# Layer 0: the second and third capacity search of a turn start at heads 6 and 11 instead of 5 and 10

## The chip, the core and the metric

One core of one Trainium2 chip runs the whole program. The metric is the device time of one execution in microseconds (us), the median of three runs. The engines are named as in the profile: PE is the matrix engine (PEld its weight loads), DVE the vector engine, ACT the scalar engine, POOL the general engine, SP the engine that issues most DMAs. Each has its own instruction stream and runs it in order; they meet at semaphores only.

## The reference, cut to what matters

Four layers on x of 16 x 256 tokens with 128 features: each normalises x and adds an attention and a feed-forward part. The change lies in layer 0, whose feed-forward part picks 2 of 8 experts for each token and then lets each expert keep at most CAP = 1280 of its tokens, those with the highest gates.

```python
xn = _layernorm(x, axis=-1)
x = x + _L0_attn_ref(xn, ...) + _L0_ffn_ref(xn, L0_ffn_Wr, L0_ffn_W1, L0_ffn_W2)   # 8 experts, top 2, capacity factor 1.25
```

So for each expert a threshold on the gate has to be found, above which at most 1280 tokens lie. The kernel finds it bit by bit, 30 bits for all eight experts at once: it sets the next bit in a candidate, counts the gates at or above it, and keeps the bit if the count is at least 1280.

## The kernel before, in words

**Turns and heads.** A layer's attention runs in turns, one for each of the 16 batch rows, with some lead-in and tail. A turn has 16 heads. `turn_steps` writes out the steps of a turn as one list, and each engine walks the same list in order and does its own part of each step: what stands earlier in the list stands earlier in every engine's stream. In layer 0 the turns 2 to 11 are five rounds of a hardware loop whose body holds two turns.

At head h the list has: T (scores of this row by key, PE into pT_, line 634; ACT takes the exponent from there), S (scores of the next row, PE into pS, line 611; DVE takes their maximum, `mx`, line 1411), then at most one or two pieces of the expert feed-forward (X, H, Y: lines 691, 660, 668; for Y DVE copies the token's home and `ysb`, lines 1432 and 1434). At some heads more follows: O (values, line 777) at heads 2, 6, 10, 14; M (maxima turned, line 742, DVE `stk`, line 1418) at heads 2 and 10; J (output turned, line 787, DVE `rden`, `ob`, and at the second also `X`, lines 1506 to 1513) at heads 4 and 5; P (query and key of the row after next, line 720, DVE `qkf`, line 1377, then POOL lines 1008 to 1018) at heads 6 and 7; V (values, line 726, DVE `va`, line 1396) at heads 8 and 9.

**The search.** One search settles one bit and takes five steps at five heads in a row. Step C: PE multiplies the counts with a matrix of ones (line 675, waits for `counted`), DVE makes `addb` from the sums (line 1227). Then four steps c that are DVE's alone: `thr` and `bitf` (1229, 1230); `biti` (1231); `cand` (1237); `cmp_` over 128x256 elements and the count `cnt` (1238, 1239), which signals `counted`. Every c step waits for the one before it. Three searches a turn, ten turns, 30 bits. A step C or c is the last thing at its head.

**The two score banks.** The steps S, M, J, P, V and C of a layer all write pS, which has two banks in layer 0, taken in turn. A use waits (`S_free`) until DVE is through with the use two before it. T and the S behind it are issued as one pair, so a T also waits for the bank of its S.

Of the kernel before, what the change touches and what calls it, by code (L numbers as in the profile page):

```python
# [66 lines left out]
BLOCK_TURNS = {0: range(2, 14), 2: range(1, 14)}  # L67
SCATTERS = {0: {-2: 8, -1: 18, 0: 19, 1: 19}, 2: {-2: 6, -1: 13, 0: 13}}
SEARCH_STEPS, SEARCHES_A_TURN, MARKS_A_SEARCH = 5, 3, 6
SEARCH_TURNS = range(2, 12)  # L70
CAPACITY_TURN = 12

# [18 lines left out]
def blocks_of(layer, n):  # L91

    if layer not in SORTED or n not in BLOCK_TURNS[layer]:
        return 0, 0
    first = BLOCKS_A_TURN[layer] * (n - BLOCK_TURNS[layer][0])
    return first, max(0, min(BLOCKS_A_TURN[layer], BLOCKS[layer] - first))


def feed_forward_plan(layer):


    if layer == 1:
        nh = ny = 8
        need = [min(m + 2, nh - 1) for m in range(ny)]
    else:
        nh, ny = NHC, 1
        need = [NHC - 1]
    pieces, m = [], 0
    for k in range(nh):
        pieces.append(("H", k))  # L110
        if m < ny and k >= need[m] + 1:
            pieces.append(("Y", m))
            m += 1
    pieces += [("Y", mm) for mm in range(m, ny)]
    return pieces, nh, ny, need
# [16 lines left out]
def turn_steps(layer, n):  # L132


    here, ahead, far, behind = (0 <= m < B for m in (n, n + 1, n + 2, n - 1))
    if layer in SORTED:

        nb, pieces = blocks_of(layer, n)[1], []
        for i in range(nb + 2 if nb else 0):
            pieces += [(kind, i - lag) for lag, kind in enumerate("XHY") if 0 <= i - lag < nb]  # L140
    else:
        pieces = feed_forward_plan(layer)[0] if here else []
    if layer == 1:
        when = lambda cond, *steps: list(steps) if cond else []
        added, turned = EARLY[1] + n, GROUPS + EARLY[1] + n - 1
        adds, turns = here and added < GROUPS, here and GROUPS + EARLY[1] <= turned < 2 * GROUPS
        add = lambda part: when(adds, ("m", 4 * added + 2 + part))
        if AHEAD_FROM <= n:
            turned, turns = 2 * GROUPS + n - AHEAD_FROM, True
        chooses = n in CHOICES  # L150
        frame = when(turns, ("q", turned)) + ["F"] + when(behind, ("B", 0)) + when(here, ("Z", 0)) + ["F"] + add(0)
        frame += when(turns, ("x", turned)) + ["F"] * 2 + when(here and behind, ("e", 0)) + when(chooses, ("k", 0))
        frame += when(ahead, ("G", 0)) + add(1) + ["F"]
        frame += when(here, ("N", 0)) + ["F"] + when(turns, ("a", turned)) + ["F"] + add(2) + ["F"]
        frame += when(chooses, ("k", 1)) + ["F"] + when(ahead, ("R", 0)) + ["F"] + when(turns, ("b", turned)) + ["F"]
        frame += add(3) + when(chooses, ("k", 2)) + ["F"] + when(here, ("A", 0))
    else:
        frame = []
        for h in range(H):
            frame += ([("T", h)] if here else []) + ([("S", h ^ 1)] if ahead else []) + ["F"]  # L160
            frame += [("D", h)] if here else []
            if here and h >= LAG + NG - 1 and (h - LAG) % NG == NG - 1:
                frame += [("O", (h - LAG) // NG)]
            if behind:
                frame += {LAG - 1: [("O", NJ - 1)], LAG + 1: [("J", 0)], LAG + 2: [("J", 1)]}.get(h, [])
                if layer == 3:
                    frame += {LAG + 5: [("Q", 0)], LAG + 7: [("W", 0)], H - 1: [("w", 0)]}.get(h, [])
            if here and h == MAXIMA_AT[1]:
                frame += [("M", 1)]
            if far and h - PROJECT_AT in (0, 1):  # L170
                frame += [("P", h - PROJECT_AT)]
            if ahead and h - VALUES_AT in (0, 1):
                frame += [("V", h - VALUES_AT)]
            if ahead and h == MAXIMA_AT[0]:
                frame += [("M", 0)]
            if layer == 0 and n in SEARCH_TURNS and h < SEARCHES_A_TURN * SEARCH_STEPS:

                k, part = divmod(h, SEARCH_STEPS)
                frame += [("c", 10 * k + part) if part else ("C", k)]
            if layer == 0 and n == CAPACITY_TURN:  # L180
                frame += {2: [("u", 0)], 5: [("U", 0)], 8: [("U", 1), ("U", 2)]}.get(h, [])
            if far:
                frame += {PACK_AT: [("K", 0)], SPREAD_AT[0]: [("K", 1)], SPREAD_AT[1]: [("K", 2)]}.get(h, [])
    slots, done, placed, steps = frame.count("F"), 0, 0, []
    for step in frame:
        if step == "F":
            done += 1
            upto = -(-len(pieces) * done // slots) if layer != 1 else min(len(pieces), done)
            steps += pieces[placed:upto]
            placed = max(placed, upto)  # L190
        else:
            steps.append(step)
    steps += pieces[placed:] + ([("E", 0)] if here else [])
    used, out = {}, []
    for kind, k in steps:
        ring = RING.get(kind)
        out.append((kind, k, used.get(ring, 0)))
        used[ring] = used.get(ring, 0) + 1
    return out


def ring_uses(layer, ring, n):
    return sum(RING.get(kind) == ring for kind, _, _ in turn_steps(layer, n))


class Turn:


    def __init__(self, layer, n, loop=None):
        self.layer, self.n, self.loop = layer, n, loop  # L210
        self.steps = turn_steps(layer, n)
        self.par = n % 2
# [93 lines left out]
def build(nc, d, out):  # L306
    ctx = ExitStack()
    with ctx:
# [8 lines left out]
        def sem(name):  # L317
            if name not in sems:
                sems[name] = ctx.enter_context(nc.semaphore(name))
            return sems[name]  # L320
# [187 lines left out]
        def uses_behind_maxima(layer, n):  # L508
            steps = turn_steps(layer, n)
            at = [step[:2] for step in steps].index(("M", 0))  # L510
            return sum(RING.get(kind) == "S" for kind, _, _ in steps[at + 1:])
# [5 lines left out]
        def _(pe):  # L517
# [119 lines left out]
            def take_turn(turn):  # L637
# [4 lines left out]
                for at, (kind, k, local) in enumerate(turn.steps):  # L642
# [29 lines left out]
                    elif kind == "C":  # L672
                        first = SEARCHES_A_TURN * SEARCH_TURNS[0] - 1
                        pe.wait_ge(sem("counted"), PRIMED + turn.count(SEARCHES_A_TURN, k - first))
# [1101 lines left out]
```

How the kernel before makes its waits and increments, by code:

```python
    def wait(self, mark):  # L266
        self.eng.wait_ge(self.sem, mark)
# [248 lines left out]
        @block.tensor  # L516
        def _(pe):
            pe.wait_ge(sem("ld_id"), full["ld_id"])
            def phase_a(l):
                def turned(g):
                    pe.wait_ge(sem("xn_ready"), PRIMED + l * (NT // 4) + g + 1)
                    pe.wait_ge(sem("xts_ready"), PRIMED + l * (NT // 4) + g - 1)
                    for u in range(4):
                        ins = pe.transpose(pS[:, g % 2, u * P:(u + 1) * P], XN[:, 4 * g + u, 0:P], ident[:, :])
                    ins.then_inc(sem("turned"), 1)
# [1 line left out]
                def logits(g):  # L529
                    pe.wait_ge(sem("xts_ready"), PRIMED + l * (NT // 4) + g + 1)
                    pe.wait_ge(sem("logits_copied"), PRIMED + min(l, 3) * (NT // 4) + g - 1)
                    for u in range(4):
                        t = 4 * g + u
                        ins = pe.matmul(pT_[:, g % 2, u * 16:u * 16 + EXPERTS[l]], XT[:, t * P:(t + 1) * P],
                                        wr[l][:, :], start=True, stop=True)
                    ins.then_inc(sem("logits"), 1)
# [7 lines left out]
            def turn_late(l, g):  # L544
                pe.wait_ge(sem("xn_ready"), PRIMED + l * GROUPS + g + 1)
                pe.wait_ge(sem("logits_copied"), PRIMED + l * GROUPS + g)
                for u in range(4):
                    ins = pe.transpose(pT_[:, 1, u * P:(u + 1) * P], XN[:, 4 * g + u, 0:P], ident[:, :])
                ins.then_inc(sem("turned"), 1)
```

## Time and profile before

| | us |
|---|---|
| runs | 1784.44, 1779.46, 1778.70 |
| median | 1779.46 |
| the profiled execution | 1778.93 |
| its span, first to last instruction | 1776.6 |
| PE busy | 1490.2 (84%) |
| DVE busy | 1148.6 (65%) |
| ACT busy | 866.3 (49%) |
| POOL busy | 443.5 (25%) |

Matmuls overlap in the records, so a busy PE is not PE at its peak. The turns with searches, 2 to 11, take about 178 to 518 us of the span.

### The profile page before, as it was taken

What the parts mean: (1) busy time and instruction counts of PE and PEld (TensorE: products, weight loads), DVE (VectorE), ACT (ScalarE), POOL (GpSimd) and SP (SyncE); (2) the same over time, 40 slices, a digit from 0 to 9 for tenths busy, and PEclk for the clock granted to TensorE, in tenths of its full rate; (3) what the DMA queues carried; (4) which work ended last, traced back from release to release, by engine and by line L of the source; (5) the groups of instructions that cost most, each with busy time, mean ns of one, the idle gap of its engine ahead of it and who ended that gap; (6) DMA issues with size and microseconds to landing.
All of it is one profiled execution on the core that took longest, in us unless ns stands there. A gap on an engine that the chain in (4) does not pass through costs nothing.

```text
span 1776.6 us, 40935 instructions
## 1 busy us (share of the span) xinstructions
PE 1490.2 (84%) x11707; PEld 938.9 (53%) x11707; DVE 1148.6 (65%) x3266; ACT 866.3 (49%) x1971; POOL 443.5 (25%) x542
## 2 busy tenths in 40 slices
PE   5356789999998959989996578899999699999997
PEld 4112556666565447778885135455554255555554
DVE  6733566667566747666665556666667577777774
ACT  1012344544444524434442045566665268888887
POOL 3465223223222202222222631122222210000000
PEclk9566799999898969999996589999999789999999
DMA  8341354544443422223320223344442011111110
GB/s 281 109 136 57 102 158 130 179 130 142 146 152 100 122 90 102 96 97 143 143 96 21 98 80 122 114 139 139 139 139 77 21 49 52 50 51 49 47 51 12
DMA packets 127879, 184.82 MB, mean 104 GB/s; under 512 B 14656, under 2 KB 107216, under 8 KB 125344
## 3 DMA queue, kind: packets, MB, share of 16 engines
q1 hardware_dynamic: 94864, 144.54, 25.2%
q10 hardware_dynamic: 26112, 25.17, 4.8%
q0 software_dynamic: 6816, 14.02, 2.2%
q8 instruction: 45, 0.74, 0.2%
q14 instruction: 42, 0.34, 0.1%
HBM read 148.44 MB, written 42.84 MB: 108 GB/s over the span
## 4 chain that ended last, share of the span: by engine, by line
PE 59%; DVE 18%; issue 11%; ACT 4%; DMA 3%; POOL 2%; another core or an unknown queue 1%; DVEq 1%; SPq 1%; ACTq 0%; POOLq 0%
PE pO L777 8%; PE pT_ L634 7%; PE pH L568 6%; PE pH L660 6%; PE pY L668 6%; PE pY L581 5%; DVE mx L1411 4%; PE pS L720 3%; PE pS L742 3%; ACT pex L894 2%; PE pT_ L632 2%; PE pT_ L534 2%; DVE ob L1507 1%; PE pY L589 1%; DMA stk<-packed_qk 1%
## 5 line engine op out<-in xcount | busy, mean ns | idle before, releaser
L894 ACT ACTIVATE pex<-pT_ 128x512 f32<-128x512 f32 (+1 forms) x768 | 427.1, 560 | 479.8 <-PE pT_ L634 292.7
L1411 DVE TENSOR_REDUCE mx<-pS 128x2 f32<-128x512 f32 x512 | 347.5, 689 | 153.3 <-PE pS L611 95.4
L634 PE MATMUL pT_<-stk 32*128 32x256 f16 x1024 | 200.6, 282 | 90.9 <-DMA stk<-packed_qk 30.4
L948 POOL DMA_INDIRECT home_y<-ysb,home x117 | 115.1, 984 | 538.3 <-DVE ysb L1434 280.5
L611 PE MATMUL pS<-stk 32*128 32x256 f16 x1024 | 207.1, 291 | 28.3 <-DVEq L1154 17.6
L777 PE MATMUL pO<-pex,va 128*9 128x256 f32 (+1 forms) x3072 | 201.8, 383 | 2.7 <-ACT pex L894 2.7
L634 PEld LDWEIGHTS pT_<-stk 32*128 32x128 f16 x1024 | 55.3, 93 | 206.0 <-issue 85.7
L887 ACT ACTIVATE wb<-pH,b 128x256 f32<-128x256 f32 x256 | 107.3, 470 | 112.9 <-PE pH L568 112.5
L581 PE MATMUL pY<-wb,w 128*128 128x256 f32 x512 | 130.7, 392 | 11.0 <-DVE wb L1450 11.0
L568 PE MATMUL pH<-XT,w 128*128 128x256 f32 (+1 forms) x512 | 133.1, 388 | 1.0
L660 PE MATMUL pH<-xsT,wb 128*128 128x128 f32 x888 | 133.2, 295 | 0.3 <-ACT xsT L863 0.3
L898 ACT ACTIVATE pT_<-later 128x384 f32<-128x384 f32 x256 | 126.6, 495 | 8.1
L668 PE MATMUL pY<-wb,hbs 128*128 128x128 f32 x888 | 128.5, 288 | 1.5 <-DVE ysb L1436 0.2
L1418 DVE SCALAR_TENSOR_TENSOR stk<-pS,stk 128x512 f16<-128x512 f32 x94 | 65.0, 691 | 94.4 <-PE pS L742 71.9
L660 PEld LDWEIGHTS pH<-xsT,wb 128*128 128x128 f32 x888 | 113.2, 199 | 22.3 <-issue 20.2
L668 PEld LDWEIGHTS pY<-wb,hbs 128*128 128x128 f32 x888 | 107.4, 191 | 25.9 <-issue 21.2
L923 ACT ACTIVATE xts<-pO 128x256 f32<-128x256 f32 x192 | 72.8, 379 | 87.6 <-PE pO L777 76.7
L581 PEld LDWEIGHTS pY<-wb,w 128*128 128x128 f32 x512 | 96.5, 194 | 31.7 <-DVE wb L1450 14.5
L777 PEld LDWEIGHTS pO<-pex,va 128*9 128x9 f32 x3072 | 66.9, 92 | 82.0 <-issue 31.6
L1058 POOL DMA_INDIRECT sorted_x<-XN,slot x96 | 93.0, 968 | 67.8 <-DVEq L1195 32.1
L1016 POOL CAST qk<-qkf 128x512 f16<-128x512 f32 x48 | 29.6, 616 | 312.6 <-DVE qkf L1387 294.6
L568 PEld LDWEIGHTS pH<-XT,w 128*128 128x128 f32 x512 | 96.7, 194 | 19.9 <-ACT wb L887 7.5
(226 smaller groups left out, 2564.0 us busy)
## 6 DMA issues: line engine op xcount, KB each, us to landing
wb<-in_w SPq DMA_DIRECT2D x72, 514.0 KB
stk<-packed_qk ACTq DMA_DIRECT2D x96, 256.0 KB, 2.7
wb<-in_w SPq DMA_DIRECT2D x39, 578.0 KB
packed_qk<-qk SPq DMA_DIRECT2D x144, 128.0 KB, 1.9
wb<-gates_turned SPq DMA_DIRECT2D x8, 2048.0 KB, 7.1
pex<-gates_turned SPq DMA_DIRECT2D x8, 2048.0 KB, 7.0
xsb<-sorted_x SPq DMA_DIRECT2D x111, 64.5 KB, 4.0
sorted_x<-in_c_places SPq DMA_DIRECT2D x4, 1548.0 KB, 15.2
```

The costliest lines, as they stand in the source:

```text
L568: ins = pe.matmul(bank[:, half * T:(half + 1) * T], w, XT[:, bass.ts(turn.row(), T)], start=True, stop=True)
L581: ins = pe.matmul(pY[:, 0:T], w2[1][:, 2 * m + half, :], hb[:, m % 4, half * T:(half + 1) * T], start=False, stop=2 * m + half == 15)
L611: return pe.matmul(bank[:, part * T:(part + 1) * T], stk[rows, side, j, part * P:(part + 1) * P], stk[rows, side, j, T:2 * T], start=True, ...
L634: return pe.matmul(bank[:, part * T:(part + 1) * T], key, stk[rows, side, j, 0:T], start=True, stop=True)
L660: ins = pe.matmul(pH[:, local % 2, f * P:(f + 1) * P], wb[:, place_, f * P:(f + 1) * P], xsT[:, ring, :], start=True, stop=True)
L668: ins = pe.matmul(pY[:, 0:P], hbs[:, ring, f * P:(f + 1) * P], wb[:, place_, FF + f * P:FF + (f + 1) * P], start=(f == 0), stop=(f == NF - 1))
L777: ins = pe.matmul(pO[32 * g:32 * g + DH + 1, q0:T], va[:, par ^ back, kc, h, :], pex[:, h % 8, kc * T:kc * T + T - q0], start=(kc == 0), s ...
L887: ins = act.activation(hb[:, k % 4, half * T:(half + 1) * T], bank[:, half * T:(half + 1) * T], ACT.Relu, bias=b1[1][:, 2 * k + half:2 * k ...
L894: ins = act.activation(pex[:, k % 8, 0:n], bank[:, 0:n], ACT.Exp)
L898: ins = act.activation(bank[:, 0:n], later[:, :], ACT.Copy)
L948: pool.indirect_dma_start(YH, bass.IndirectOffsetOnAxis(ap=home[:, place_:place_ + 1], axis=0), ysb[:, place_, :], None).then_inc(sem(f"ho ...
L1411: ins = dve.tensor_reduce(mx[:, :, j, col], bank.rearrange("p (c n) -> p c n", c=2), AX.X, ALU.max)
```

## The change

The heads at which the searches of a turn start become a table: 0, 6 and 11, where they were 0, 5 and 10. The five steps of a search still stand at five heads in a row. So the second search moves by one head, from 5 to 9 to 6 to 10, the third from 10 to 14 to 11 to 15, and the head without a step is now 5 instead of 15. No instruction is added, removed or resized.

```diff
+SEARCH_HEADS = (0, 6, 11)
...
-            if layer == 0 and n in SEARCH_TURNS and h < SEARCHES_A_TURN * SEARCH_STEPS:
-
-                k, part = divmod(h, SEARCH_STEPS)
-                frame += [("c", 10 * k + part) if part else ("C", k)]
+            if layer == 0 and n in SEARCH_TURNS:
+                for k, head in enumerate(SEARCH_HEADS):
+                    if h == head:
+                        frame += [("C", k)]
+                    elif head < h < head + SEARCH_STEPS:
+                        frame += [("c", 10 * k + h - head)]
```

Line numbers of the changed kernel are three higher from there on. The engines ACT, POOL and SP have the same rows in the same order as before; PE and DVE change.

PE, the first turn of the loop, from J of head 5 to the pair T, S of head 7, before. `xts` marks the product of J, `cnt` that of C, `wq` that of P; `pT_` and `pS` from `stk` are the pair of a head:

```order
L787 MATMUL pS<-ident,xts 128x128 x4
...
L675 MATMUL pS<-cnt,onesm 128x8
...
L634 MATMUL pT_<-stk 128x256
L611 MATMUL pS<-stk 128x256
...
L660 MATMUL pH<-xsT,wb 128x128 x4
...
L777 MATMUL pO<-pex,va 9x256 x8
...
L720 MATMUL pS<-XT,wq 128x256 x2
```

The same place in the change:

```order
L790 MATMUL pS<-ident,xts 128x128 x4
...
L637 MATMUL pT_<-stk 128x256
L614 MATMUL pS<-stk 128x256
...
L663 MATMUL pH<-xsT,wb 128x128 x4
...
L780 MATMUL pO<-pex,va 9x256 x8
...
L723 MATMUL pS<-XT,wq 128x256 x2
...
L678 MATMUL pS<-cnt,onesm 128x8
```

C moved from ahead of head 6's pair to behind its P. The order of uses of the two banks was S, J, C, S, P, S and is S, J, S, P, C, S: head 6's S now takes the bank of head 5's S, and head 7's S that of P.

PE, heads 10 and 11 of the same turn, before: M (`mx`), C, the pair of head 11, its H (`xsT`).

```order
L742 MATMUL pS<-ident,mx 128x128 x4
...
L675 MATMUL pS<-cnt,onesm 128x8
...
L634 MATMUL pT_<-stk 128x256
L611 MATMUL pS<-stk 128x256
...
L660 MATMUL pH<-xsT,wb 128x128 x4
```

And in the change:

```order
L745 MATMUL pS<-ident,mx 128x128 x4
...
L637 MATMUL pT_<-stk 128x256
L614 MATMUL pS<-stk 128x256
...
L663 MATMUL pH<-xsT,wb 128x128 x4
...
L678 MATMUL pS<-cnt,onesm 128x8
```

C moved behind head 11's pair and H. Head 11's S no longer takes the bank of M; head 12's S now takes that of head 11's S, where it took that of C.

DVE, the end of that turn and the first S of the next, before: the last step of the third search (`cmp_`, `cnt`) at head 14, the maximum of head 15's S, that head's copies, and the maximum of head 0's S with `addb` behind it.

```order
L1238 TENSOR_TENSOR cmp_<-key,cand 128x256
...
L1239 TENSOR_REDUCE cnt<-cmp_ 128x8
...
L1411 TENSOR_REDUCE mx<-pS 128x2
...
L1432 CAST home<-xsb 128x1
L1434 COPY ysb<-pY 128x128
...
L1411 TENSOR_REDUCE mx<-pS 128x2
...
L1227 SCALAR_TENSOR_TENSOR addb<-pS,bitf 128x8
```

And in the change:

```order
L1414 TENSOR_REDUCE mx<-pS 128x2
...
L1435 CAST home<-xsb 128x1
L1437 COPY ysb<-pY 128x128
...
L1241 TENSOR_TENSOR cmp_<-key,cand 128x256
...
L1242 TENSOR_REDUCE cnt<-cmp_ 128x8
...
L1414 TENSOR_REDUCE mx<-pS 128x2
...
L1230 SCALAR_TENSOR_TENSOR addb<-pS,bitf 128x8
```

The two long instructions of the search's last step now stand right ahead of the maximum of the next turn's first S.

## Rows read from the trace of the kernel before

**Rows 1.** The page: its first line, and the chain by engine

```profile
span 1776.6 us, 40935 instructions
...
PE 59%; DVE 18%; issue 11%; ACT 4%; DMA 3%; POOL 2%; another core or an unknown queue 1%; DVEq 1%; SPq 1%; ACTq 0%; POOLq 0%
```

**Rows 2.** Turns 4, 5 and 10: length, busy of five engines, clock, DMA

```profile
253.75:285.41 31.66, 29.34 (x264) 19.76 (x264) 21.31 (x60) 15.01 (x32) 9.34 (x10) 1.00 0.49 147
285.41:318.69 33.28, 30.81 (x266) 20.33 (x266) 21.83 (x62) 15.01 (x32) 9.36 (x10) 0.95 0.47 145
...
450.21:486.43 36.22, 33.93 (x264) 21.88 (x264) 21.31 (x60) 15.11 (x32) 9.34 (x10) 0.86 0.40 127
```

**Rows 3.** Line 675, C's product: what ended PE's idle time before it

```profile
  DVE mx L1411: 11.7, 11
  DVE cnt L1239: 11.6, 9
```

**Rows 4.** Timeline of PE, turn 7, heads 5 to 7: start, duration, work

```profile
359.51 0.66 PE L787 MATMUL pS<-ident,xts 128*128 128x128 f32 x4
361.26 0.38 PE L675 MATMUL pS<-cnt,onesm 128*128 128x8 f32 x2 [1.10 <-DVE mx L1411]
361.74 0.28 PE L634 MATMUL pT_<-stk 32*128 32x256 f16 x1
...
364.13 1.13 PE L720 MATMUL pS<-XT,wq 128*128 x4
365.19 0.28 PE L634 MATMUL pT_<-stk 32*128 32x256 f16 x1
```

**Rows 5.** Timeline of DVE over the same heads

```profile
359.62 0.46 DVE L1238 TENSOR_TENSOR cmp_<-key,cand 128x256 f32<-128x256 f32 x1 [0.22 <-DVE ob L1507]
360.11 0.42 DVE L1239 TENSOR_REDUCE cnt<-cmp_ 128x8 f32<-128x256 f32 x1
360.45 0.68 DVE L1411 TENSOR_REDUCE mx<-pS 128x2 f32<-128x512 f32 x1
...
365.48 0.88 DVE L1377 SCALAR_TENSOR_TENSOR qkf<-pS,bq,rope 128x256 f32<-128x256 f32 x2 [1.88 <-PE pS L720]
```

**Rows 6.** Timeline of PE, turn 7, heads 10 to 12

```profile
371.13 0.28 PE L634 MATMUL pT_<-stk 32*128 32x256 f16 x1 [0.23 <-DVE mx L1411]
...
372.69 0.66 PE L742 MATMUL pS<-ident,mx 128*128 128x128 f32 x4
...
374.28 0.28 PE L634 MATMUL pT_<-stk 32*128 32x256 f16 x1 [0.43 <-DVE stk L1418]
...
375.69 0.28 PE L634 MATMUL pT_<-stk 32*128 32x256 f16 x1
```

**Rows 7.** Timelines of DVE and POOL, heads 8 to 10

```profile
369.81 0.65 DVE L1237 TENSOR_TENSOR cand<-thr,biti 128x8 int32<-128x8 int32 x1 [0.24 <-DVE va L1396]
...
373.53 0.69 DVE L1418 SCALAR_TENSOR_TENSOR stk<-pS,stk 128x512 f16<-128x512 f32 x1 [0.20 <-PE pS L742]
...
369.14 1.29 POOL L1008 TENSOR_TENSOR qkf<-qkf 128x512 f32<-128x512 f32 x1
...
373.18 1.16 POOL L1018 TENSOR_TENSOR qk<-qkf,qk 128x512 f16<-128x512 f32 x1
```

**Rows 8.** Timelines of PE and DVE, head 0 of turn 7

```profile
350.65 0.28 PE L634 MATMUL pT_<-stk 32*128 32x256 f16 x1
...
351.88 0.28 PE L634 MATMUL pT_<-stk 32*128 32x256 f16 x1 [0.35 <-DVE mx L1411]
...
350.95 0.28 DVE L1434 COPY ysb<-pY 128x128 f32<-128x128 f32 x1
351.14 0.68 DVE L1411 TENSOR_REDUCE mx<-pS 128x2 f32<-128x512 f32 x1
```

**Rows 9.** The chain in order of time, head 6 of turns 5 and 6

```profile
297.98 1.65 PE pO L777 x16
299.63 2.01 PE pS L720 x4
...
331.55 0.98 PE pO L777 x16
332.53 1.06 PE pS L720 x4
```

## The prediction, made before the changed kernel ran

> **What bounds the kernel now.** I read the page first, then busy time by turn, then line 675, then the timelines of PE, DVE and POOL through one ordinary turn. The page's chain runs through PE for 59% and through DVE for 18% [rows 1]. Within the turns that search, PE is busy 29 to 31 us of 32 to 33 [rows 2], so a turn's length is PE's work plus the places where PE stands still for DVE. The change adds no work. It can only move such places, so the question is which wait comes last at each head.
>
> There are four kinds of them per turn that the search has a hand in. At head 5, PE stands 1.10 us before C until the maximum of head 5's S is taken [rows 4]. That maximum is late because DVE puts the last step of the first search, `cmp_` and `cnt`, ahead of it: 359.62 to 360.53, 0.91 us [rows 5]. Over the run this idle time before C is 11.7 us in 11 cases [rows 3], about one a turn. At head 10 PE waits 0.43 us for `stk`, at head 9 0.23 us for a maximum [rows 6], and at head 0 0.35 us for a maximum [rows 8].
>
> **The change part by part.** I replay turn 7 with C at its new places, with the durations of its own rows. A wait's price is read off as PE's start behind DVE's end: at head 0 the maximum ends at 351.82 and T starts at 351.88 [rows 8], so 0.06.
>
> *Head 5, a gain.* Without C, the pair of head 6 needs the bank of head 5's S, which the maximum frees at 360.45 + 0.68 = 361.13 [rows 5]. It starts at 361.19 where it started at 361.74 [rows 4]: 0.55 earlier. The wait itself stays, since `cmp_` and `cnt` of the first search still stand ahead of that maximum.
>
> *Heads 6 and 7, a loss.* P starts 2.39 behind the pair [rows 4], so at 363.58, and ends 1.13 later at 364.71. DVE starts `qkf` 365.48 - 365.26 = 0.22 behind P's end and takes 0.88 [rows 4, 5]: 364.93 to 365.81. Before, head 7's S took another bank and its pair followed P at once, at 365.19 [rows 4]. Now the uses run S, P, C, S, so it takes the bank of P and waits for `qkf`: 365.87. C fits into that gap. Against before this is 0.68 late, the gain of head 5 included. The kernel before has the same shape at head 10, M, C, pair, and there PE does wait for DVE's `stk` [rows 6]. DVE has no slack to start `qkf` sooner: it already waits 1.88 for P [rows 5].
>
> *Heads 7 to 9, a little back.* `cand` took 0.65 at head 8, and it ends when POOL's line 1008 does (370.46 against 370.43) [rows 7]; the maximum behind it is what PE waits 0.23 for at head 9 [rows 6]. Now `biti` stands there and `cand` moves behind it to head 9, off POOL's instruction. Nothing in the rows shows `biti` beside such an instruction, so this is bounded by 0 and 0.23 a turn; I take 0.21, nearest to a plain short step, and put head 10's pair 0.47 late at 371.60. By the Trainium skill, page SBUF — State Buffer, section Who interferes with whom, a cast can also claim the ports that DVE shares with POOL; by that rule `biti` would wait as `cand` did and the whole sum would be 2 us higher.
>
> *Heads 10 to 12, no gain in the end.* M starts 1.56 behind head 10's pair [rows 6], at 373.16, and ends at 373.82. Head 11's pair no longer waits for `stk` and follows M as the pair of head 7 followed P, 0.07 before its recorded end, so at 373.75 instead of 374.28: 0.53 early. But `cmp_` and `cnt` of the second search now stand at head 10 behind `stk`, ahead of head 11's maximum. `stk` starts 0.18 behind M's end and takes 0.69 [rows 6, 7]: to 374.69. Then 0.91 for the two, which may start 0.08 before their forerunner ends, as the maximum behind `cnt` does [rows 5]: to 375.52. Then the maximum: to 376.12, and head 12's pair, which needs that bank, at 376.18 instead of 375.69. On top, POOL's line 1018 [rows 7] moves with P's copies to some 373.7 to 374.85, and `cmp_`, ready at 374.61, meets it as `cand` met line 1008: 0.25 more. The heads after that are PE's alone. So the turn is 0.7 longer from head 5 to head 12; bounds 0.2 (no meeting with POOL, `qkf` 0.2 sooner) and 0.9 (head 9 gives nothing).
>
> *Head 0, a loss.* The third search now ends at head 15. DVE has `ysb` ending at 351.23 and goes straight to the maximum, 351.14 to 351.82 [rows 8]. Now `cmp_` and `cnt` come between: 351.15 to 352.06, the maximum to 352.66, and head 1's pair at 352.72 instead of 351.88: 0.84 late. C of head 0 waits for `cnt` too, but the pair behind it waits longer, so that is covered. At the end of the loop's body some of DVE's time is the branch, which I price at 0.6 for the ends concerned, and where a turn starts late for another reason, or has no search (turn 12), it costs nothing. I take 8 turn ends of 10 at 0.7: 5.6 us; bounds 4 and 8.4.
>
> *Sum.* 10 turns x 0.7 = 7.0, and 5.6: 12.6 us. The profiled execution took 1778.93 (0.5 under the median of 1779.46), so 1791.5. With the bounds, 10 x 0.2 + 4 = 6 and 10 x 0.9 + 8.4 = 17.4: 1785 to 1796.5.
>
> *PE's clock.* Of the nine turns 3 to 11 four ran below a granted clock of 1.00, the others at 1.00; turn 5 at 0.95 took 33.28 where turn 4 took 31.66 [rows 2], so a dip costs about 1.6 us. In turn 5 the slow products are those of head 6, right behind the idle time at head 5: O took 1.65 there and 0.98 in turn 6 [rows 9]. The change shortens that idle time a little and makes two others as long as half to one us, at heads 7 and 0. I let the number of dips stand and put the case of more of them among the rivals. Fewer of them, all four gone, would give 6.5 back.
>
> **The rivals.**
> *A: the waits only go.* If nothing waits at heads 7, 12 and 0, the change gives 0.55 at head 5 and, at heads 10 and 11, the 0.43 wait and the slot of C, about 1.0: 1.55 a turn, 15.5 us, 1763.5, faster. It decides if DVE frees P's bank before PE is through C, so if `qkf` took under some 0.3 us, and if `cmp_` and `cnt` were hidden at both new heads. For it: the idle time before C is real, 11.7 us [rows 3]. Against: `qkf` takes 0.88 [rows 5] and there is no product but C between P and the pair.
> *B: it cancels.* The gains at heads 5, 9 and 11 are 0.55, 0.23 and up to 1.0 and the losses at heads 7, 12 and 0 come out smaller, at their lower bounds or hidden behind waits for the stk DMA: 0 to 5 us, some 1781.
> *C: more dips.* Three longer idle times a turn instead of one: if four more turns dip, 6.5 us on top, 1798. For it: four of nine turns already dip. Against: the total idle time of a turn grows by only about 1.2 us. The Trainium skill, page TensorE: Matmul & The Clock Gate, section A second HAM failure mode: psum-queue depth-cycling, tells of short idle times between groups of matmuls over cycling PSUM banks that make the clock swing; by that rule this rival gains.
> *D: it does nothing.* PE's and DVE's rows do change order, so only if all waits were covered elsewhere; it is within B.
>
> **How the numbers follow.** Chances: forecast 0.66 (1785 to 1797), A 0.07, B 0.15, C 0.12. Under 0.3%, 5.3 us, a measurement of this kernel can't be told from no change, so "same" is 1774 to 1785. A is faster, 0.07; B is the same, 0.15; the rest is slower, 0.78. The range takes in B's middle and C, and leaves out A: 1780 to 1800.
>
> **What would show it.** In the new profile head 6 (pair to pair) is about 4.7 us instead of 3.45 with an idle time of PE ended by DVE's `qkf`, head 6's pair starts 1.7 behind the second J instead of 2.23, head 10 2.15 instead of 3.15, head 11 2.4 to 2.7 instead of 1.41, head 0 about 2.0 instead of 1.23. An ordinary turn is about 33 us instead of 31.7. The forecast is wrong if the pair of head 7 follows P at once, if `cnt` at head 15 ends before the copies of the last Y, or if the turns with a low clock change from four to none or to most.

## The result, and the profile after

The changed kernel took 1790.85 us in the median of 13 runs, the kernel before 1778.70 beside it: a ratio of 1.0065, interval 1.0046 to 1.0084. Slower by 12 us, where 12.6 had been worked out. Of all executions here one counts as slow, the profiled one of e4, 1.5% above the shortest of e4, and e4's ratio leaves it out. The profiled execution's span is 13.4 us longer than before [rows 1], with the same 40935 instructions and PE at 60% of the chain. The page of the changed kernel, its first line and its chain by engine:

```profile
span 1790.0 us, 40935 instructions
...
PE 60%; DVE 18%; issue 10%; ACT 4%; DMA 3%; POOL 2%; another core or an unknown queue 1%; DVEq 1%; SPq 0%; ACTq 0%; POOLq 0%
```

Busy time over the nine turns 3 to 11, first of the kernel before, then of the changed one. The columns are start and end, length, busy time and count of PE, PEld, DVE, ACT and POOL, then PE's mean granted clock (share of 2.4 GHz), the DMA share and GB/s:

```profile
220.97:518.08 297.11, 272.55 (x2377) 181.82 (x2378) 196.58 (x558) 134.98 (x288) 84.17 (x90) 0.97 0.49 148
```

```profile
222.92:529.53 306.61, 272.42 (x2377) 182.43 (x2377) 193.12 (x558) 135.79 (x288) 83.92 (x90) 0.97 0.47 143
```

PE is busy for as long as before, at the same mean clock; the nine turns are 9.50 longer all the same. So it is idle time of PE that was added. Of the other 3.9 us of the span, 0.7 lie in turn 2 and 3.2 in turn 12, where PE's clock was low at three more heads (12 to 14) than before; a second profile of the same kernel (e6 below) has these at full clock. What lies ahead of turn 2 is 1.3 longer and what lies behind turn 12 is 1.2 shorter.

Where the idle time lies, turn 7 shows. PE and DVE of the changed kernel at heads 5 to 7, against [rows 4, 5]:

```profile
369.35 0.65 PE L790 MATMUL pS<-ident,xts 128*128 128x128 f32 x4
371.03 0.28 PE L637 MATMUL pT_<-stk 32*128 32x256 f16 x1 [1.03 <-DVE mx L1414]
...
373.42 1.13 PE L723 MATMUL pS<-XT,wq 128*128 x4
374.39 0.28 PE L678 MATMUL pS<-cnt,onesm 128*128 128x8 f32 x2
375.71 0.28 PE L637 MATMUL pT_<-stk 32*128 32x256 f16 x1 [1.04 <-DVE qkf L1380]
```

```profile
369.46 0.46 DVE L1241 TENSOR_TENSOR cmp_<-key,cand 128x256 f32<-128x256 f32 x1 [0.22 <-DVE ob L1510]
369.95 0.42 DVE L1242 TENSOR_REDUCE cnt<-cmp_ 128x8 f32<-128x256 f32 x1
370.29 0.68 DVE L1414 TENSOR_REDUCE mx<-pS 128x2 f32<-128x512 f32 x1
...
374.77 0.88 DVE L1380 SCALAR_TENSOR_TENSOR qkf<-pS,bq,rope 128x256 f32<-128x256 f32 x2 [1.72 <-PE pS L678]
```

The wait at head 5 is still there, 1.03 instead of 1.10, still for the maximum that stands behind `cmp_` and `cnt`. What went is C's place behind it: head 6's pair starts 1.68 behind J, where it was 2.23. And a new wait of 1.04 stands at head 7: its pair needs the bank of P, which `qkf` empties from 374.77 to 375.65. The row of `qkf` names C (L678) as what ended its wait, as C came last; it starts 0.22 behind the end of P (374.55), as before. In the kernel before, that pair followed P with no wait.

Heads 10 to 12, PE and then DVE, with POOL's line 1021 (1018 before), against [rows 6, 7]:

```profile
382.97 0.66 PE L745 MATMUL pS<-ident,mx 128*128 128x128 f32 x4
383.56 0.28 PE L637 MATMUL pT_<-stk 32*128 32x256 f16 x1
...
385.43 0.39 PE L678 MATMUL pS<-cnt,onesm 128*128 128x8 f32 x2 [0.39 <-DVE cnt L1242]
386.03 0.28 PE L637 MATMUL pT_<-stk 32*128 32x256 f16 x1 [0.21 <-DVE mx L1414]
```

```profile
383.86 0.69 DVE L1421 SCALAR_TENSOR_TENSOR stk<-pS,stk 128x512 f16<-128x512 f32 x1 [0.89 <-PE pS L745]
384.46 0.46 DVE L1241 TENSOR_TENSOR cmp_<-key,cand 128x256 f32<-128x256 f32 x1
384.96 0.42 DVE L1242 TENSOR_REDUCE cnt<-cmp_ 128x8 f32<-128x256 f32 x1
385.29 0.68 DVE L1414 TENSOR_REDUCE mx<-pS 128x2 f32<-128x512 f32 x1
...
383.46 1.17 POOL L1021 TENSOR_TENSOR qk<-qkf,qk 128x512 f16<-128x512 f32 x1
```

The pair of head 11 no longer waits for `stk`; one head on, C waits 0.39 for `cnt` and the pair behind it 0.21 for the maximum. It starts at 386.03, 0.06 behind that maximum's end.

Head 0 of the same turn, PE and then DVE, against [rows 8]:

```profile
359.74 0.28 PE L637 MATMUL pT_<-stk 32*128 32x256 f16 x1
...
361.12 0.39 PE L678 MATMUL pS<-cnt,onesm 128*128 128x8 f32 x2 [0.62 <-DVE cnt L1242]
361.73 0.28 PE L637 MATMUL pT_<-stk 32*128 32x256 f16 x1 [0.21 <-DVE mx L1414]
```

```profile
360.00 0.28 DVE L1437 COPY ysb<-pY 128x128 f32<-128x128 f32 x1
360.20 0.42 DVE L1241 TENSOR_TENSOR cmp_<-key,cand 128x256 f32<-128x256 f32 x1
360.65 0.42 DVE L1242 TENSOR_REDUCE cnt<-cmp_ 128x8 f32<-128x256 f32 x1
360.98 0.68 DVE L1414 TENSOR_REDUCE mx<-pS 128x2 f32<-128x512 f32 x1
```

From pair to pair it is 1.99 where it was 1.23, and here too the pair starts right behind the end of the maximum (361.66, the pair 361.73). Line 678 now has a single releaser, with nearly twice the count's time in [rows 3]:

```profile
  DVE cnt L1242: 21.5, 36
```

### The profile page after: what moved, and what is told of

It reads as the page before. It is cut to its first block, busy times and chain, and to the rows that moved or that the text cites. A ratio compares the mean times of both kernels' runs of the same rounds, so it can differ in the third digit from the quotient of the medians.

```text
span 1790.0 us, 40935 instructions
## 1 busy us (share of the span) xinstructions
PE 1490.8 (83%) x11707; PEld 940.9 (53%) x11707; DVE 1144.5 (64%) x3266; ACT 867.1 (48%) x1971; POOL 443.3 (25%) x542
## 4 chain that ended last, share of the span: by engine, by line
PE 60%; DVE 18%; issue 10%; ACT 4%; DMA 3%; POOL 2%; another core or an unknown queue 1%; DVEq 1%; SPq 0%; ACTq 0%; POOLq 0%
PE pO L780 8%; PE pT_ L637 7%; PE pY L671 6%; PE pH L663 6%; PE pH L571 6%; PE pY L584 5%; DVE mx L1414 3%; PE pS L745 3%; PE pS L723 3%; ACT pex L897 2%; PE pT_ L635 2%; PE pT_ L537 2%; PE pY L592 1%; DVE ob L1510 1%; DMA stk<-packed_qk 1%
## 5 line engine op out<-in xcount | busy, mean ns | idle before, releaser
L584 PE MATMUL pY<-wb,w 128*128 128x256 f32 x512 | 129.7, 389 | 11.4 <-DVE wb L1453 11.4
```

The source lines that it names most:

```text
L584: ins = pe.matmul(pY[:, 0:T], w2[1][:, 2 * m + half, :], hb[:, m % 4, half * T:(half + 1) * T], start=False, stop=2 * m + half == 15)
```

## The experiments

My theory: two things set the price of a search step. One is the order of uses of the two score banks, in that the pair behind a C takes the bank of whatever stood ahead of that C. The other is what stands ahead of a maximum on DVE, `cmp_` and `cnt` above all. Rival 1: what counts is the distance of a C from the count ahead of it. Rival 2: the time went into more stretches of low clock on PE.

Each variant writes the steps out by head: the entry 10 is C of the second search, 11 to 14 its four further steps, and so for 0 and 20. What stands in `SEARCH_FIRST_AT` is placed ahead of the head's O and P instead of last. The cuts below set these tables against that of the changed kernel; the loop that reads them is left out, and a long line is broken in two. All lengths in the table are from pair to pair in turns at full clock, read from the timelines (e1 has one such turn, turn 7), with head 0 of the odd turns; in even turns, which open the loop's body, it is 0.2 to 0.3 longer. The nine turns 3 to 11 are taken whole from one profile each.

| kernel | head 0 | 5 | 6 | 9 | 10 | 11 | ordinary turn | nine turns | their clock | against before |
|---|---|---|---|---|---|---|---|---|---|---|
| before | 1.23 | 3.03 | 3.45 | 1.93 | 3.15 | 1.41 | 31.66 | 297.11 | 0.97 | |
| changed | 1.99 | 2.48 | 4.68 | 1.63 | 2.15 | 2.47 | 32.95 | 306.61 | 0.97 | 1.0065 (1.0046 to 1.0084) |
| e1 | 2.04 | 3.03 | 3.45 | 1.93 | 2.26 | 1.53 | 31.68 | 310.28 | 0.91 | 1.0019 (0.9986 to 1.0051) |
| e2 | 2.03 | 2.48 | 3.58 | 1.69 | 2.15 | 2.44 | 31.90 | 304.69 | 0.94 | 1.0024 (0.9991 to 1.0057) |
| e3 | 1.26 | 2.48 | 4.68 | 1.63 | 2.15 | 2.47 | 32.20 | 291.52 | 1.00 | 0.9978 (0.9943 to 1.0013) |
| e4 | 1.25 | 2.21 | 3.45 | 1.93 | 3.19 | 1.41 | 30.91 | 282.86 | 0.99 | 0.9883 (0.9811 to 0.9954) |
| e5 | 1.24 | 1.66 | 3.58 | 1.64 | 2.30 | 1.57 | 29.43 | 268.97 | 0.99 | 0.9823 (0.9797 to 0.9850) |
| e6 | 2.00 | 2.48 | 4.68 | 1.63 | 2.15 | 2.48 | 32.94 | 306.63 | 0.97 | 1.0118 (1.0083 to 1.0153) |
| e7 | 2.00 | 2.21 | 3.45 | 1.93 | 3.16 | 1.41 | 31.60 | 291.33 | 0.98 | 0.9950 (0.9925 to 0.9975) |

e1 to e4 ran on one chip, e5 to e7 on another, each set beside the kernel before on the same chip. The changed kernel ran beside e5 and e7 only, so e1 to e4 are set against it by heads and turns, not by time. The profile of e4 is of an execution of 1787.38 us, against its median of 1770.83; its nine turns ran at 0.99 of the clock and are 14.3 shorter than those of the kernel before, so what it lost lies outside them.

**e1: the third search alone is moved.**

```diff
-SEARCH_HEADS = (0, 6, 11)
+SEARCH_AT = {0: (0,), 1: (1,), 2: (2,), 3: (3,), 4: (4,), 5: (10,), 6: (11,), 7: (12,), 8: (13,), 9: (14,),
+             11: (20,), 12: (21,), 13: (22,), 14: (23,), 15: (24,)}
```

> Third search alone at heads 11 to 15, the second back at 5 to 9. Theory (each C's neighbours in the bank order, and cmp_ and cnt ahead of a maximum): head 6 is 3.45 again and head 5 3.03; head 10 is 2.15, head 11 some 1.75 (C's slot, no wait, since cnt of the second search is long done), head 0 2.0: an ordinary turn 31.7 to 31.8, the whole within 2 us of before (1779 to 1781). Rival 1 (a C that stands close behind the count of the search ahead of it pays): the third search has a head more of distance and the first one a head less, so it cancels as well, but head 0's loss goes with the wait for cnt, not with the late maximum. Rival 2 (the time went into more dips of PE's clock): an ordinary turn unchanged against before and the total set by the number of dips.

By head it came out near to the theory: 2.04, 3.03 and 3.45 as expected, 2.26 at head 10 where 2.15 was expected, and a C at head 11 that costs 0.12 more than none (1.53, where 1.75 was expected). The ordinary turn is 31.68, as before. But the whole is 1791.37 against 1783.93 on that chip, and the nine turns are the longest of all, at a clock of 0.91:

```profile
223.68:533.96 310.28, 286.82 (x2377) 187.97 (x2378) 193.67 (x555) 134.70 (x288) 84.43 (x90) 0.91 0.45 141
```

So the expected total missed. In the nine turns it is low clock: in eight of them head 1 or 2 was slow, and in six head 6, and these heads together took some 24 us more than at full clock, where the same sum is 9.3 in the kernel before. The ratio's interval takes in 1, so for the time this run is inconclusive; for the heads it is not.

**e2: C of the second search ahead of O and P.**

```diff
-SEARCH_HEADS = (0, 6, 11)
+SEARCH_FIRST_AT = {6: (10,)}
+SEARCH_AT = {0: (0,), 1: (1,), 2: (2,), 3: (3,), 4: (4,), 7: (11,), 8: (12,), 9: (13,), 10: (14,),
+             11: (20,), 12: (21,), 13: (22,), 14: (23,), 15: (24,)}
```

> The change, with C of the second search ahead of O and P at head 6 instead of behind P; its other steps stay. Theory: the pair of head 7 then takes the bank of C, not that of P, and follows P at once: head 6 falls from 4.68 to about 3.75 (3.45 and C's slot of 0.3), an ordinary turn from 32.95 to 32.0, the whole some 9 us under the changed kernel, 1781 to 1783. Rival 1 (distance to the count): C is a little closer to its count, so no gain, head 6 stays at 4.7 and the whole near 1791. Rival 2 (dips): the ordinary turn stays near 32.95.

PE at heads 6 and 7 of turn 7:

```profile
368.55 0.28 PE L637 MATMUL pT_<-stk 32*128 32x256 f16 x1 [1.03 <-DVE mx L1414]
...
369.87 0.29 PE L678 MATMUL pS<-cnt,onesm 128*128 128x8 f32 x2
...
371.07 1.13 PE L723 MATMUL pS<-XT,wq 128*128 x4
372.13 0.28 PE L637 MATMUL pT_<-stk 32*128 32x256 f16 x1
```

The wait for `qkf` is gone and the pair follows P at once; head 6 falls from 4.68 to 3.58, and C's own slot is 0.13, under the 0.3 expected. C stands nearer to its count than in the change, so rival 1 is wrong here. An ordinary turn is 1.05 shorter. The nine turns are only 1.9 shorter than in the change, as their clock was 0.94 and not 0.97. The whole is 1787.75 against 1783.93 for the kernel before on that chip, and the ratio's interval takes in 1: the time settles nothing here, the heads do.

**e3: the third search ends at head 14.**

```diff
-SEARCH_HEADS = (0, 6, 11)
+SEARCH_AT = {0: (0,), 1: (1,), 2: (2,), 3: (3,), 4: (4,), 6: (10,), 7: (11,), 8: (12,), 9: (13,), 10: (14,),
+             11: (20,), 12: (21,), 13: (22,), 14: (23, 24)}
```

> The change, with the last two steps of the third search (cand; cmp_ and cnt) both at head 14, so that head 15 is free of them. Theory: DVE goes from the copies of the last Y straight to the maximum of head 0: head 0 falls from 2.0 to 1.23 (2.2 to 1.46 at the loop's end), the heads 5 to 12 stay as in the change, an ordinary turn 32.2, the whole 5 to 7 us under the changed kernel, some 1784 to 1786. Rival 1 (distance to the count) expects the same here. Rival 2 (dips): ordinary turn unchanged at 32.95.

PE and DVE at head 0 of turn 7:

```profile
352.90 0.28 PE L633 MATMUL pT_<-stk 32*128 32x256 f16 x1
...
354.15 0.28 PE L633 MATMUL pT_<-stk 32*128 32x256 f16 x1 [0.37 <-DVE mx L1410]
```

```profile
353.22 0.28 DVE L1433 COPY ysb<-pY 128x128 f32<-128x128 f32 x1
353.41 0.68 DVE L1410 TENSOR_REDUCE mx<-pS 128x2 f32<-128x512 f32 x1
```

Head 0 is back at 1.26 and all other heads are as in the change, so the 0.73 there is the two instructions of the step at head 15. The ordinary turn, 32.20, is as expected and still 0.54 longer than before. The time, 1778.83, is not longer than before's 1783.93 on that chip (0.9978, with 1 in the interval), where some 5 to 7 us more than before had been expected. In the profiled execution nothing in the nine turns ran at low clock, but that execution was the shortest of the ten (1772.33), and how the other nine ran is not shown:

```profile
223.48:515.00 291.52, 261.04 (x2377) 178.02 (x2376) 195.14 (x558) 135.72 (x288) 83.90 (x90) 1.00 0.49 151
```

**e4: the kernel before, with the first search ended at head 3.**

```diff
-SEARCH_HEADS = (0, 6, 11)
+SEARCH_AT = {0: (0,), 1: (1,), 2: (2,), 3: (3, 4), 5: (10,), 6: (11,), 7: (12,), 8: (13,), 9: (14,),
+             10: (20,), 11: (21,), 12: (22,), 13: (23,), 14: (24,)}
```

> The kernel before, with the last step of the first search (cmp_ and cnt) at head 3 behind cand, instead of head 4. Theory: the 1.10 us idle time before C at head 5 is due to cmp_ and cnt standing ahead of the maximum of head 5's S; moved to head 3 they lie where the bank order lets PE go on, so head 5 falls from 3.03 to about 2.1 and heads 3 and 4 stay at 1.41 and 1.85: 9 us less than before, near 1770. Rival 1 (distance): C of head 5 gains only if it is cnt it waits for; the trace names the maximum, so it would move little. Rival 2 (dips): if the idle time at head 5 shrinks the dips of head 6 go too, up to 6 us more, 1764.

PE at heads 5 and 6 of turn 7, C, the pair behind it and its H:

```profile
353.88 0.38 PE L674 MATMUL pS<-cnt,onesm 128*128 128x8 f32 x2 [0.28 <-DVE mx L1410]
354.35 0.28 PE L633 MATMUL pT_<-stk 32*128 32x256 f16 x1
...
354.67 1.16 PE L659 MATMUL pH<-xsT,wb 128*128 128x128 f32 x8
```

C's wait fell from 1.10 to 0.28 and head 5 from 3.03 to 2.21, with heads 3 and 4 unchanged. So the old wait at head 5, which the change leaves standing, was made by the last step of the first search, a search that the change doesn't touch. The turn is 0.75 shorter, and the low clock at head 6 that the kernel before has in four of the nine turns is gone; one low stretch remains, at heads 1 to 3 of turn 10, after a last head of turn 9 that took 2.60 instead of 1.41. The time is under that of the kernel before, but its size is uncertain: the ratio is 0.9883, the interval 0.9811 to 0.9954, and the four executions lie between 1760.68 and 1787.38.

**e5: all of it together.**

```diff
-SEARCH_HEADS = (0, 6, 11)
+SEARCH_FIRST_AT = {6: (10, 11, 12, 13)}
+SEARCH_AT = {0: (0,), 1: (1,), 2: (2,), 3: (3, 4), 9: (14,), 11: (20,), 12: (21,), 13: (22,), 14: (23, 24)}
```

> All moves that the runs so far point to: the first search ends at head 3; C of the second stands ahead of O and P at head 6 and its next three steps right behind it, where the vector engine waits for P anyway, cmp_ and cnt at head 9; the third runs from head 11 to 14 with its last two steps at 14. Theory (bank order and cmp_ with cnt ahead of a maximum): head 0 1.25, head 5 about 1.75, head 6 about 3.6, head 9 1.7, head 10 2.2, head 11 1.5, an ordinary turn 29.4 to 29.7 against 31.66 before, no dips in the turns 3 to 11 but for a late stk DMA: 20 us less than before and 5 more for the dips, some 25 us under the kernel before. Rival 1 (distance to the count): C's of the first two searches are no nearer than before, so it expects a gain too, but keeps head 6 at 3.45 and head 10 at 3.15. Rival 2 (dips alone): the ordinary turn stays near 31, the gain is 5 us.

```profile
219.90:488.87 268.97, 259.61 (x2378) 176.85 (x2378) 194.08 (x556) 134.07 (x288) 83.91 (x90) 0.99 0.52 162
```

1745.16 us against 1775.56 for the kernel before on that chip, a ratio of 0.9823 (0.9797 to 0.9850): better than both kernels. It is 30 us under the kernel before, where some 25 had been expected. The ordinary turn is 29.43; turn 13, which has no search at all, takes 29.13 (head 0 starts at 526.98 there and the next turn at 556.11). Measured against that turn the searches, which cost 2.5 us a turn before, cost 0.3. The nine turns are 28.1 shorter than in the profile before. One low stretch is left, at heads 1 and 2 of turn 3, after a last head of turn 2 that took 2.62. All the moves act at once here, so this run alone does not share out the gain among them.

**e6: the changed kernel once more, beside e5 and e7.** It is the changed kernel with no edit.

> The changed kernel itself, beside the others on one chip. Theory: ordinary turn 32.95, head 0 2.0, head 6 4.68, head 11 2.47 as before, five or more dips in the turns 3 to 11, and slower than before by 0.5 to 0.8%. If rival 2 held the difference would follow the number of dips and could vanish on another chip.

Every head is as in the first profile to 0.02, and the nine turns are 306.63 against 306.61. Four of the nine ran at low clock in places (6, 7, 10 and 11), in six stretches: the five or more dips that were expected are there as stretches, not as turns. On this chip the loss was 1.2%, some 19 us, more than in the first pairing, and more than expected. Where the other 7 us lie is not shown: the profiled execution was the shortest of four (1788.39, against a median of 1794.62).

**e7: a step at head 15 and nothing else.** e4, with the third search's last step a head later.

```diff
-             10: (20,), 11: (21,), 12: (22,), 13: (23,), 14: (24,)}
+             10: (20,), 11: (21,), 12: (22,), 13: (23,), 15: (24,)}
```

> The kernel before with the first search ended at head 3 (which had one dip, after a late DMA, and an ordinary turn of 30.91), and the last step of the third search put at head 15 instead of 14, nothing else. Theory: head 0 rises from 1.25 to 2.0, the other heads stay, an ordinary turn 31.7. On the dips: if the idle time at head 0 alone brings them, they come back at heads 1 and 2 in at least four of the turns 3 to 11, for another 1.5 us each; if they hang on the idle time at head 5 or at head 7, there are none and the nine turns take some 289 to 290 us against 282.86.

PE at heads 0 and 1 of turn 4:

```profile
251.97 0.28 PE L633 MATMUL pT_<-stk 32*128 32x256 f16 x1
...
253.38 0.39 PE L674 MATMUL pS<-cnt,onesm 128*128 128x8 f32 x2 [0.64 <-DVE cnt L1238]
254.19 0.28 PE L633 MATMUL pT_<-stk 32*128 32x256 f16 x1 [0.42 <-DVE mx L1410]
254.51 1.87 PE L659 MATMUL pH<-xsT,wb 128*128 128x128 f32 x8
```

```profile
220.35:511.68 291.33, 271.11 (x2377) 180.91 (x2377) 194.74 (x558) 135.29 (x288) 84.14 (x90) 0.98 0.49 151
```

Head 0 rises to 2.00 by this one step, as in the change. And low clock comes back behind it, at heads 1 and 2 of the turns 4, 6 and 8 (H takes 1.87 above, 1.16 at full clock in e4's lines). Turn 10 is slow there too, but in e4 as well, and in both its head 0 is 1.21 and stands behind a late last head of turn 9. So the step brought three low stretches, one fewer than the least expected. They stand behind the longer head 0 of the even turns (2.17 to 2.22), none behind that of the odd ones (1.98 to 2.01). The nine turns are 8.5 longer than e4's: 5.8 more at head 0, 3.0 more at low clock and 0.3 less elsewhere. e4 ran on the other chip, and there is one profile of each.

## Why the prediction came out, step by step

*Head 5.* 0.55 of gain, 3.03 to 2.48 measured; e4 shows that what remains belongs to the first search.

*Heads 6 and 7.* Head 6 was put at 365.87 - 361.19 = 4.68 and measured 4.68. e2 takes the bank of P out of the order and the loss goes, so the cause is shown.

*Heads 7 to 9.* 0.21 of gain expected, 0.23 measured (2.28, 1.79, 1.63 against 2.29, 1.71, 1.93). The size was right and the reason for it was not: `biti` was taken for a plain short step, but it does meet POOL's line 1011 (1008 before). DVE, POOL and PE in turn 7:

```profile
380.31 0.36 DVE L1234 CAST biti<-bitf 128x8 int32<-128x8 f32 x1 [0.23 <-DVE va L1399]
380.58 0.68 DVE L1414 TENSOR_REDUCE mx<-pS 128x2 f32<-128x512 f32 x1
...
379.35 1.29 POOL L1011 TENSOR_TENSOR qkf<-qkf 128x512 f32<-128x512 f32 x1
...
381.41 0.28 PE L637 MATMUL pT_<-stk 32*128 32x256 f16 x1
```

In nine of the ten turns it took 0.34 to 0.38 instead of 0.16 and ended with POOL's instruction. The rule of the Trainium skill (page SBUF — State Buffer, section Who interferes with whom), that a cast can claim the ports shared with POOL, agrees with this row. What it would have added to the sum did not come: `biti` took 0.36 where `cand` had taken 0.65, and the maximum behind it ended at 381.26, early enough for head 10's pair, which starts at 381.41 without a wait.

*Heads 10 to 12.* Head 10 was put at 2.15 and is 2.15. Head 11 was put at 376.18 + 0.25 - 373.75 = 2.68 and is 2.47: here a term was mis-sized. `cmp_` was to lose 0.25 by meeting POOL's line 1018; it met its last 0.17 and took 0.46 instead of about 0.42. Without the 0.25 the replay gives 2.43. So heads 5 to 12 lose 0.5 a turn, not 0.7.

*Head 0.* 0.84 expected, 0.76 measured in an ordinary turn (1.23 to 1.99), and 0.7 at the ends of the loop's body (1.46 to 2.18 at turn 8) where 0.6 was priced. Summed over the nine turns it is 6.3, against the 5.6 of the sum. This term and the one above are off to opposite sides: 5.1 (ten times 0.51) and 6.3 stand in place of 7.0 and 5.6, together 11.4 in place of 12.6. That the medians differ by 12 is in part luck: the two errors nearly cancel, and in e6 the same kernel with the same heads lost 19.

*PE's clock.* The number of slow turns was held equal. It was four of nine before, five in the change and four in e6, and the nine turns ran at 0.97 in all three profiles. What the slow heads took beyond their length at full clock is 9.3 us in each of the three. So the clock made none of the 9.5: the heads add 10.9 (nine times 0.51, and 6.3 at head 0), and 1.1 of it is not seen because the last head of turn 3, 2.50 instead of 1.41 in the kernel before, was not late in the change; the rest is small differences. That is the change's result, not a rule: rival C was given 0.12, and e1 and e2 show it at work. e1's ordinary turn is before's, and yet its nine turns are 13 us longer.

*The rivals.* A fell, since waits did arise at heads 7, 12 and 0. B, and D within it, fell since the losses came near to their sizes in the sum, and the interval of the ratio, some 8 to 15 us, leaves out B's 0 to 5. Distance to the count fell with e2 for head 6. For heads 11 and 0 no run separates it: C does wait for `cnt` there, and it is read off the rows alone that the pair behind C starts right at the end of the maximum, for which the bank order makes it wait with or without C. That the clock did it alone fell with the heads, which are longer in turns at full clock, and with e6, which repeats every one of them.

## What to carry to other kernels

When a step that takes a bank of a small ring is moved, write out the ring's order before and after: with two banks, what pays is the use right behind the moved one, which now takes the bank of the use ahead of it. If that use has a slow reader (here `qkf`, 0.88), the product that had nothing to do with either stalls. Look for what stands ahead of the wait's releaser on its own engine: the idle time at head 5 fell from 1.10 to 0.28 by moving a step of another search by one head. A replay of one ordinary turn with its own durations, ends and bank order gave every head to about 0.2 us here, which was enough to tell a loss from a gain.

## What the runs showed of the hardware

What I had not expected is how often the granted clock of PE is low right after idle times of about 1 us. In the profiles with 1.24 to 1.26 at head 0 of an ordinary turn and at most 2.48 at head 5 (e3, e4, e5) the mean clock of the nine turns is 0.99 to 1.00. With about 2.0 at head 0 it is 0.97, 0.91, 0.94, 0.97 and 0.98 (changed, e1, e2, e6, e7), and in the kernel before, with 1.23 and 3.03, 0.97. e7 against e4 points to the idle time at head 0: with it the low level (1.2 instead of 2.4 GHz) stands behind head 0 in three turns in which e4 has none. It is one profile of each, on two chips, so this is likely and not shown. The Trainium skill, page TensorE: Matmul & The Clock Gate, section A second HAM failure mode: psum-queue depth-cycling, tells of short idle times between groups of matmuls that make the clock swing. These runs agree in part: in e7's turn 4 low clock follows idle times of 0.64 and 0.42, while e3 has 1.03 and 1.04 at heads 5 and 7 of turn 7 and a clock of 1.00 throughout its nine turns. Why e1 and e2 had so many more low stretches than the changed kernel, with the same or less idle time in a turn, and why low clock also comes at head 6 behind a 2.48 at head 5 in the change but never in e3's nine turns, stays open.
